# Two inverse roots of LayerNorm as one GpSimd operation, at the place of the second

**Profile.** The page is one execution under the profiler, slowest core; times in us unless marked ns, Lnnn a source line. Parts: engine busy times, 40 slices in busy tenths (PEclk is TensorE's granted clock), DMA queues, the critical chain, the costliest instruction groups (busy, mean ns, idle before and its releaser), DMA issues.

```text
span 784.1 us, 14765 instructions
## 1 busy us (share of the span) xinstructions
PE 660.5 (84%) x4844; PEld 571.8 (73%) x4859; DVE 568.1 (72%) x1102; ACT 412.1 (53%) x1378; POOL 576.4 (74%) x648
## 2 busy tenths in 40 slices
PE   5788899999999999999999999999858450888860
PEld 3576778889798888988888898878756440777750
DVE  5211799687896989698698969878898505599991
ACT  1346666676667566665756667566642120144430
POOL 5011177869689888988889888899999964077774
PEclk9789999999999999999999999999998775799995
DMA  4100000000000000000000000000000001333310
GB/s 142 55 0 15 14 1 14 15 1 14 1 18 13 27 2 28 14 16 15 15 25 5 28 2 15 1 15 12 4 15 9 6 28 38 74 104 104 95 62 23
DMA packets 19318, 21.34 MB, mean 27 GB/s; under 512 B 4272, under 2 KB 14607, under 8 KB 19244
## 3 DMA queue, kind: packets, MB, share of 16 engines
q1 hardware_dynamic: 14124, 9.69, 4.8%
q0 software_dynamic: 5120, 10.70, 4.1%
HBM read 11.29 MB, written 9.58 MB: 27 GB/s over the span
## 4 chain that ended last, share of the span: by engine, by line
PE 52%; POOL 20%; DVE 15%; issue 5%; ACT 5%; SPq 1%; DMA 1%; POOLq 0%; ACTq 0%; DVEq 0%
PE bank L424 36%; PE bank L428 16%; POOL pv L1523 10%; POOL routed L1561 4%; POOL rstd L1497 2%; DVE stats L1399 2%; DVE pv L1379 1%; DVE qk L1393 1%; POOL prob L1505 1%; DVE qk L1174 1%; DVE root_sq L1425 1%; DVE root_fix L1427 1%; ACT x L802 1%; ACT x L912 1%; POOL out L1574 1%
## 5 line engine op out<-in xcount | busy, mean ns | idle before, releaser
L1523 POOL TENSOR_TENSOR pv<-prob,v_tok 128x512 f32<-128x512 f32 x256 | 290.8, 1164 | 2.5
L1174 DVE TENSOR_TENSOR qk<-bank,q_tok 128x2048 f32<-128x2048 f32 x64 | 146.2, 2286 | 20.2 <-ACT v_tok L931 20.1
L428 PE MATMUL bank<-ident,pv 128*128 128x128 f32 x1096 | 139.7, 281 | 7.3 <-POOL pv L1523 6.5
L1186 DVE TENSOR_REDUCE score<-qk 128x256 f32<-128x2048 f32 x64 | 142.6, 2270 | 0.0
L428 PEld LDWEIGHTS bank<-ident,pv 128*128 128x128 f32 x1096 | 128.1, 146 | 14.5 <-POOL pv L1523 7.9
L1574 POOL DMA_INDIRECT out<-pv,out_row x72 | 70.5, 979 | 45.6 <-ACT pv L1027 27.9
L1561 POOL DMA_INDIRECT routed<-x,dest x64 | 68.7, 1074 | 25.5 <-issue 17.4
L1494 POOL TENSOR_SCALAR var_eps<-sq_sum 128x4 f32<-128x4 f32 x64 | 14.9, 233 | 89.8 <-ACT n L802 52.5
L1497 POOL TENSOR_TENSOR rstd<-var_eps,minus_half 128x4 f32<-128x4 f32 x64 | 64.6, 1010 | 5.3
L424 PE MATMUL bank<-bias,ones_bf 128*128 128x512 bf16 (+2 forms) x176 | 61.7, 351 | 5.8 <-ACT x3T L921 2.7
L875 ACT ACTIVATE hT<-bank,cols 128x512 f32<-128x512 f32 x64 | 43.9, 687 | 36.3 <-PE bank L424 36.3
(11 more groups left out here) (230 smaller groups left out, 1435.9 us busy)
## 6 DMA issues: line engine op xcount, KB each, us to landing
y<-routed SPq DMA_DIRECT2D x72, 66.0 KB
xT<-in_L_attn_x SPq DMA_DIRECT2D x16, 256.0 KB, 2.7
out<-pv,out_row POOLq DMA_INDIRECT x72, 2.2
ew<-in_L_ffn_W POOLq DMA_DIRECT2D x2, 512.0 KB, 4.8
routed<-x,dest POOLq DMA_INDIRECT x64, 2.3
routed<-zero_rows SPq DMA_DIRECT2D x1, 528.0 KB, 4.3
w<-in_L_attn_W POOLq DMA_DIRECT2D x2, 256.0 KB, 3.2
wt<-in_L_ffn_aux_weight POOLq DMA_DIRECT2D x2, 64.0 KB, 2.2
```

The source lines that it names most:

```text
L428: return pe.matmul(out_, in_, ident[:], is_transpose=True, start=start, stop=stop, skip_group_check=True)
L1174: dve.tensor_tensor(qk[j % 2][:].rearrange("p (h g d) -> p h g d", h=HEADS, g=HEADS), k_view.unsqueeze(1).broadcast_to([P, HEADS, HEADS, HD]),
L1186: dve.tensor_reduce(score[:, j, :], qk[j % 2][:].rearrange("p (a d) -> p a d", d=HD), AX.X, ALU.add).then_inc(score_ready, 1)
L1523: last = pool.tensor_tensor(pv[j][:, part * quarter * P:(part + 1) * quarter * P] .rearrange("p (g h d) -> p g h d", g=quarter, h=HEADS), ...
```

**Timings so far.**

- median of 3 runs: 784.15 us (784.14 to 785.46)
- the profiled execution's own time, its span: 785.93 us, 784.1 us
- PE busy: 660.5 us, 84% of the span
- POOL busy: 576.4 us, 74%
- DVE busy: 568.1 us, 72%
- ACT busy: 412.1 us, 53%
- chain that ended last: PE 52%; POOL 20%; DVE 15%; issue 5%; ACT 5%

**Reference program.**

```python
        x = x + linear_attention(x, Wq, bq, Wk, bk, Wv, bv, Wo, bo)
        x = layer_norm(x, g1, beta1)
        y = jax.nn.relu(x @ W1 + b1) @ W2 + b2
        return layer_norm(x + y, g2, beta2)
...
    x = L0_attn_x
    x = _layernorm(x + _L0_attn_ref(...), axis=-1)
    x = _layernorm(x + _L0_ffn_ref(...), axis=-1)
    x = _layernorm(x + _L1_attn_ref(...), axis=-1)
    x = _layernorm(x + _L1_ffn_ref(...), axis=-1)
```

**Change tried.** The operation that adds eps and the power of LN1 and LN3 in a step act on one pair of 128x8 tiles, with one semaphore for both. They stand on GpSimd's list where LN1's stood; those of LN3 stood one half of `weigh(st, 3)` ahead. In steps where only one of the two runs, the operation has 128x4. LN2 stays as it was. ScalarE waits for the common semaphore before it scales for LN3 and before it scales for LN1.

```diff
+        sq_both, var_both, rstd_both = (sb(n, [P, 2, TILES]) for n in ("sq_both", "var_both", "rstd_both"))
+        sq_sum[1], sq_sum[3] = sq_both[:, 0, :], sq_both[:, 1, :]
...
+        rstd[1], rstd[3] = rstd_both[:, 0, :], rstd_both[:, 1, :]
...
-                st.wait(act, rstd_ready[k], lag)
+                if k == 2:
+                    st.wait(act, rstd_ready[k], lag)
+                else:
+                    act.wait_ge(both_ready, st.s - LAG_MLP + 1)
...
+            def rsqrt_both(st):
+                ready = [k for k, lag in ((1, LAG_MLP), (3, LAG_TANH)) if st.runs(lag)]
+                if not ready:
+                    return
+                for k in ready:
+                    st.wait(pool, squared[k], LAG_MLP if k == 1 else LAG_TANH)
+                part = slice(ready[0] // 2, ready[-1] // 2 + 1)
+                n = (ready[-1] - ready[0]) // 2 + 1
+                pool.tensor_scalar(var_both[:, part, :], sq_both[:, part, :], 1.0 / P, EPS_LN, ALU.mult, ALU.add
+                                   ).then_inc(both_eps, 1)
+                pool.wait_ge(both_eps, st.s - LAG_MLP + 1)
+                pool.tensor_tensor(rstd_both[:, part, :], var_both[:, part, :],
+                                   minus_half[:, 0:TILES].unsqueeze(1).broadcast_to([P, n, TILES]), ALU.pow
+                                   ).then_inc(both_ready, 1)
...
                 weigh(st, 2, LAG_OUT)
-                rsqrt_of(st, 3, LAG_TANH)
                 weigh(st, 3, LAG_OUT, (0, 1))
-                rsqrt_of(st, 1, LAG_MLP)
+                rsqrt_both(st)
                 weigh(st, 3, LAG_OUT, (2, 3))
```

More of the change, by code:

```diff
@@ L191, in build @@
         sq_sum = {k: sb(f"sq_sum{k}", [P, TILES]) for k in (1, 2, 3, 5)}
+        sq_both, var_both, rstd_both = (sb(n, [P, 2, TILES]) for n in ("sq_both", "var_both", "rstd_both"))
+        sq_sum[1], sq_sum[3] = sq_both[:, 0, :], sq_both[:, 1, :]
+        both_eps, both_ready = sem("both_eps"), sem("both_ready")
         squared = {k: sem(f"squared{k}") for k in (1, 2, 3, 5)}
```

**Effect.** Run time went up by 4.5%.

The kernel became slower: 821.15 us (median of 4 runs, 817.33 to 822.99) against 784.81 us before on the same chip, a ratio of 1.0449 with a 95% interval of 1.0419 to 1.0478, or 36.3 us. The profiled execution took 817.33 us, with a span of 815.6 us, 31.5 us more than the span of 784.1 us before; it is the fastest of the four.

The account below looks back on a forecast made before the run. TensorE was taken to bound the steady step; a stall of about 1.5 us over 14 to 16 steps adds 21 to 24 us (35 to 40 us if the power costs by the element), giving 808 us, range 799 to 824 us.

Parts of the forecast that it names:

- TensorE sets the steady step: Steady step: 36 turns run on TensorE without a gap, so a wait there lengthens the step by as much.
- less work on GpSimd doesn't shorten the steady step: GpSimd loses one eps addition (0.27 us) and one power (1.01 us), but the step does not wait for it.
- the wait for LN1's squares is what delays LN3's root: GpSimd is free at about 435.3, but LN1's squares end at 436.16, so LN3's root starts only then.
- the power of 128x8 most likely costs as one of 128x4: Joined power on GpSimd: 1.01 us at either width, held a little likelier than cost by the element.
- the two cases I had priced: Joined power: equal cost, 1.5 us stall and 21 to 24 us in all; by element, 2.5 us and 35 to 40.
- the case of equal cost: Joined power ends at 437.5, x2's turn begins at 438.75, and TensorE stands about 1.5 us a step.
- 14 to 16 steps pay: The stall recurs in each of the 14 to 16 steps in which LN3 runs.
- the early and late ones may give a little back: Early and late steps, where TensorE has less to do, may return a little; no size given.
- TensorE might make up the stand at later waits: Strongest opposing case: GpSimd's list sets the step, 1.28 us less in 15 steps, about 765 us; chance of faster 0.03.

**Why the prediction was right in its direction and mechanism, and 13 us short.**

The main cause, outright: LN3's root, which TensorE needs first, can't start before LN1's squares are summed, and the joined power takes 1.63 us where LN3's own took 1.01. ScalarE's scaling for LN3 starts 2.04 us late for that, TensorE stands 2.09 us ahead of the turn (the transpose) of the scaled LN3 tile, and a steady step is 2.07 us longer (36.94 us against 34.87). Of the 31.5 us between the two spans, 26.0 us lie in the 12 steps from step 5 to step 17.

**That TensorE sets the steady step, and a stand there lengthens it by as much: right.** It had no wait of note ahead of this turn before, and the 2.09 us come back as 2.07 us of step. The page Perfetto Trace Analysis of the Trainium skill (section Optimizing Scalar/DVE Operations) says of ScalarE and VectorE that if they "aren't saturated, but are causing bubbles on other engines, breaking up instructions may allow work to be completed sooner". The same held for GpSimd here: with the operation broken up again, LN3's half first but both behind the same wait, the stand is 1.46 us in place of 2.09.

**That less work on GpSimd doesn't shorten the steady step: right.** Its busy time fell from 576.4 to 566.5 us, and in the step shown it idles 1.05 us for LN1's squares, ahead of the joined operation; the kernel took 36.3 us more.

**That the wait for LN1's squares is what delays LN3's root, and not its place behind the weighing: right.** With the joined operation put back ahead of the weighing the kernel took 819.96 us (the kernel before took 785.04 us on the chip of this run and of those below), and TensorE stood 2.10 us, as it does behind the weighing; GpSimd idled 3.28 us. Moving LN3's own root alone behind the weighing costs something too (802.47 us, 0.65 us a step), but this time is hidden in the wait as soon as LN1's squares are waited for. With the joined wait and two powers of 128x4 the kernel took 812.13 us, 1.44 us a step; I had forecast a stand of 1.5 us for equal costs and that run had 1.46.

**That the power of 128x8 most likely costs as one of 128x4: wrong, and the step that moved the number most.** It takes 1.63 us against 1.01, 0.62 us more, between the two cases I had priced (1.01 and 2.0 us). With 0.62 us added to the 1.5 us the forecast for a step becomes 2.1 us, which is what was measured; over the 15 steps in which both roots run, that is 31 us in place of 22.5. The 808 us followed the case of equal cost. The width costs this only because of the joined wait: with LN3's own root at its old place and 128x8 wide, the kernel took 792.30 us, 0.20 us a step.

**That 14 to 16 steps pay: right; that the early and late ones may give a little back: not so.** In steps 3 and 4, the first two with LN3, TensorE already waited for the scaled x before, and waits 2.14 us longer in each after. Before, then after:

```profile
66.04 0.42 PEld L428 LDWEIGHTS bank<-ident,x 128*128 128x128 f32 x4 [2.46 <-ACT x L789]
...
94.26 0.42 PEld L428 LDWEIGHTS bank<-ident,x 128*128 128x128 f32 x4 [2.08 <-ACT x L789]
```

```profile
62.88 0.42 PEld L433 LDWEIGHTS bank<-ident,x 128*128 128x128 f32 x4 [4.60 <-ACT x L797]
...
93.34 0.42 PEld L433 LDWEIGHTS bank<-ident,x 128*128 128x128 f32 x4 [4.22 <-ACT x L797]
```

Of the next 12 steps ten took 2.1 us more each, the last 1.5 us, and one 3.8 us: in it the granted clock was 0.83 of full speed from 160 to 170 us, where it had been 1.00. The last part of the kernel, from step 17 on, took 5.4 us more. TensorE stood 2.15 us in step 17. In step 18, where LN3 runs alone, it waited 1.46 us and so no longer than before (1.73 us). Between the two the granted clock was 0.83 from 565 to 575 us, where it had been 1.00 from 530 to 580; and GpSimd waited 6.5 us in all for VectorE's totals, of which the trace before lists none in this part. With the joined operation ahead of the weighing the clock was 1.00 from 565 to 575 us, and the last part still took 4.5 us more. How the 5.4 us divide is not shown.

**That TensorE might make up the stand at later waits, with about 765 us: did not happen.** Its other waits in the steady part are about as long as before; for instance the ones for the choice of the expert are 4.3 us in all in both kernels.

The first part, up to step 5, took 117.1 us both before and after in the profiled executions, though its steps 3 and 4 took 2.2 and about 3 us more. Step 2 (from its turn of `attn_tok` to that of step 3), without LN3, made up for it: it lies between 30 and 60 us, where the granted clock had a mean of 0.73 of full speed before and of 1.00 after, and took 4.7 us less. About as much is missing between the difference of the spans, 31.5 us, and that of the medians, 36.3 us. The other three executions of the kernel after had a mean clock of 0.933 to 0.935 where the profiled one had 0.943, and took 3.4 to 5.7 us more than it; that fits, but no trace of theirs shows in which steps.

**What to carry to other kernels.**

Before two small operations are joined, ask which of their consumers comes first and which producer last: the joined operation starts with the later producer and ends with the longer run, and the first consumer pays both. Work saved on an engine that others don't wait for was worth nothing here, and the price of the join comes from three numbers: the end of the later producer, the length of the joined operation, and the slack of the first consumer. Two of them stood in the trace before; the length of the joined operation did not, and was the one that was mis-sized. If only one width of an operation stands in the trace, price both ends, fixed and proportional cost, and keep the forecast between them; here the ends were 1.01 and 2.0 us and the power took 1.63.

**What the runs showed of the hardware that was not expected.**

GpSimd's power costs by the element to a good part: 1009 ns for 128x4 and 1634 ns for 128x8, the median of the joined operations. If the cost grows evenly with the width, which two widths can't show, that is an estimate of 0.39 us that don't grow and 0.62 us for each four elements a partition. The addition of eps takes 0.20 us at either width.

The clock that TensorE was granted in the first steps differed between the traces, though the work up to 30 us is the same. The stretches from 30 to 60 us, before and then after (us, busy time and instructions of PE, PEld, DVE, ACT and POOL, then the granted clock, DMA share and GB/s):

```profile
30.00:60.00 30.00, 24.38 (x132) 19.54 (x133) 3.45 (x6) 12.24 (x36) 2.45 (x4) 0.73 0.00 1
```

```profile
30.00:60.00 30.00, 22.91 (x162) 18.91 (x161) 3.52 (x7) 15.10 (x53) 2.64 (x5) 1.00 0.04 10
```

From 30 to 45 us the kernel before ran at a granted clock of 0.50, the lower of the two levels (1.2 GHz), while the kernel after ran at 2.4 GHz from 30 to 60 us. Step 2, which lies in this stretch, took 27.6 us before and 23.0 us after, 4.7 us less. Among the four kernels of the experiments the same stretch had means of 0.73 to 0.83. What made the clock fall is not shown: TensorE was busy 17.7 of the first 30 us before and 17.8 after, and its longest idle time in them, ahead of its first instruction, was 9.3 and 9.4 us.

Over the runs of one kernel the mean clock and the time go together broadly: the kernel before took 782.87 us at a mean clock of 0.943 and 788.99 us at 0.932, and with LN3's root widened to 128x8 one execution took 784.30 us at 0.947 while the other eight took 790.98 to 793.40 us at 0.928 to 0.937.
